# Attention with score products on half of the array, TensorE's steps written out, and finer weighing

### What does this kernel compute?

```python
def _L0_attn_ref(x, W_qkv, W_o):
    B, S, d_model = x.shape
    H, d_k = (16, 8)
    qkv = jnp.einsum('bsi,oi->bso', x, W_qkv)
    Q, K, V = jnp.split(qkv, 3, axis=-1)
    Q, K, V = (to_heads(Q), to_heads(K), to_heads(V))
    Q, K = (apply_rope(Q), apply_rope(K))
    scores = jnp.einsum('bhqd,bhkd->bhqk', Q, K) / jnp.sqrt(jnp.float32(d_k))
    causal = jnp.tril(jnp.ones((S, S), dtype=bool))
    scores = jnp.where(causal, scores, -jnp.inf)
    attn = jax.nn.softmax(scores, axis=-1)
    out = jnp.einsum('bhqk,bhkd->bhqd', attn, V)
    out = out.transpose(0, 2, 1, 3).reshape(B, S, d_model)
    return jnp.einsum('bsi,oi->bso', out, W_o)

x = L0_attn_x
x = x + 0.5 * _L0_ffn_ref(_layernorm(x, axis=-1), ...)
x = x + _L0_attn_ref(_layernorm(x, axis=-1), L0_attn_W_qkv, L0_attn_W_o)
...
```

### Which lines change?

Each stack now takes 64 rows of the contraction (48 for the pairs, 3 for the maxima): even heads lie on partitions 0 to 63 and odd heads on 64 to 127. `SCORES` swaps neighbouring entries of `FILLS`, so that unit j of the exponents and unit j of the scores are on opposite sides; their products, and then their masks, are issued in turn. A mask is two products of 64 columns over 64 rows, for all heads of a unit at once, where it was one of 128 columns over 128 rows for each head. The order of units goes by eight heads (`RING` is 22), the last unit of a ring holding four heads of one side. Every stack transfer is cut in two (24 instead of 12 for a half of the heads), and so is each transfer of maxima; the maxima of the next sequence's first half are sent before the first half's stacks instead of behind them. Only the rows of the keys' stacks above 32 in each half are filled with -1 ahead; the other fills of the stacks are gone. TensorE's program is written out for the 16 sequences where it was a loop over pairs of them. The values of four heads are weighed in three pieces (key tile 0, key tile 1, key tiles 2 and 3), each when its exponents are there, and the last piece of a sequence falls into the next one. Positions of the work between the units are shifted by a few units.

The diff, cut:

```diff
+    K_QK = len(PAIRS) * DH
     K_ALL = K_QK + 3
 
-    FILLS = [(w, (h,)) for w in range(2) for h in range(4)] + [(2, (0, 1)), (2, (2, 3)), (3, (0, 1, 2, 3))]
+    ROWS = P // 2
     GROUPS = H // 4
-    UNITS = GROUPS * len(FILLS)
+    HALF = H // 2
+    side_of = lambda h: h % 2
+    FILLS = ([(w, (h,)) for w in range(2) for h in range(4)] + [(2, (0, 2)), (2, (1, 3)), (3, (0, 2, 4, 6)), (3, (1, 3, 5, 7))]
+             + [(w, (h,)) for w in range(2) for h in range(4, 8)] + [(2, (4, 6)), (2, (5, 7))])
+    SCORES = [FILLS[l ^ 1] for l in range(len(FILLS))]
+    RING = len(FILLS)
...
+    W_AT = ((6, 10, 13), (17, 21, 23))
+    W_TILES = ((0,), (1,), (2, 3))
+    W_FILLS = ((4, 8, 12), (16, 20, 22))
+    WIDE = 10
     width_of = lambda w: (NT - w) * P
-    HALF = H // 2
-    RING = len(FILLS)
-    slot_of = lambda j: j % (2 * RING)
-
...
+    V_MAXIMA, V_LAST_O, V_NORM, V_OUT, V_Q, V_K, V_HALF, V_HALF_READ = 3, 5, 6, 10, 14, 17, 22, 26
...
-        qs = [sb(f"qs{k}", [K_ALL, H, N], BF16) for k in range(2)]
-        ks = [sb(f"ks{k}", [K_ALL, H, N], BF16) for k in range(2)]
+        qs = [sb(f"qs{k}", [P, H // 2, N], BF16) for k in range(2)]
+        ks = [sb(f"ks{k}", [P, H // 2, N], BF16) for k in range(2)]
...
+        probs = sb("probs", [P, RING, N])
         oT = sb("oT", [P, N])
...
-        BLOCKS = 2 * len(PAIRS)
+        BLOCKS = 2 * 2 * len(PAIRS)
...
                 for side, stacks in enumerate((qs, ks)):
                     for n, pair in enumerate(PAIRS):
-                        sp.dma_start(stacks[k][n * DH:(n + 1) * DH, f * HALF:(f + 1) * HALF, :],
-                                     parts[side][f * P // 2:(f + 1) * P // 2, pair[side], :]).then_inc(stack_in[f], 16)
+                        for r in range(2):
+                            at, of = r * ROWS + n * DH, f * ROWS + r * ROWS // 2
+                            sp.dma_start(stacks[k][at:at + DH, f * HALF // 2:(f + 1) * HALF // 2, :],
+                                         parts[side][of:of + ROWS // 2, pair[side], :]).then_inc(stack_in[f], 16)
 
             def maxima(f, k, n):
 
                 sp.wait_ge(mT_ready, n * 2 + (f + 1))
-                sp.dma_start(qs[k][K_QK:K_ALL, f * HALF:(f + 1) * HALF, :], mT[f][:, :]).then_inc(m_in[f], 16)
+                for r in range(2):
+                    sp.dma_start(qs[k][r * ROWS + K_QK:r * ROWS + K_ALL, f * HALF // 2:(f + 1) * HALF // 2, :],
+                                 mT[f][r * 3 * HALF // 2:(r + 1) * 3 * HALF // 2, :]).then_inc(m_in[f], 16)
 
             sp.wait_ge(stacks_set[0], 4)
             stack(0, 0, 1)
@@ -630,23 +641,25 @@
                 for k in range(2):
                     maxima(1, k, i * 2 + k)
                     for f in range(2):
+                        if f == 0:
+                            maxima(0, 1 - k, i * 2 + (k + 1))
                         sp.wait_ge(exp_psum, (i * 2 + k) * UNITS + (f + 1) * UNITS // 2)
                         stack(f, k, i * 2 + (k + 3))
-                        if f == 0:
-                            maxima(0, 1 - k, i * 2 + (k + 1))
...
-        def set_stacks(engine, k, stacks, values):
-
-            for stack, value in stacks:
-                engine.memset(stack[k][:, :, :], value).then_inc(stacks_set[k], 1)
-            if values:
-                engine.memset(v_aug[k][:, :, :, :], 0.0).then_inc(stacks_set[k], 1)
-                engine.drain()
-                engine.memset(v_aug[k][:, :, :, DH:DH + 1], 1.0).then_inc(stacks_set[k], 1)
+            sp.wait_ge(m_in[0], 32 * (NB + 1))
+            sp.wait_ge(m_in[1], 32 * NB)
+
+        def set_stacks(engine, k):
+
+            for r in range(2):
+                engine.memset(ks[k][r * ROWS + ROWS // 2:(r + 1) * ROWS, :, :], -1.0).then_inc(stacks_set[k], 1)
+
+        def set_values(engine, k):
+
+            engine.memset(v_aug[k][:, :, :, :], 0.0).then_inc(stacks_set[k], 1)
...
                         act.wait_ge(exp_psum, s * UNITS + (j + 1))
                         if j % RING == 0:
-                            act.wait_ge(pv_done, s * GROUPS + (g + 1))
-                        act.activation(probs[:, slot_of(j), 0:n], ps_exp[j % 2][:, 0:n], ACT.Exp,
+                            act.wait_ge(pv_done, s * GROUPS + (2 * f + 1))
+                        if j % RING == WIDE:
+                            act.wait_ge(pv_done, s * GROUPS + (2 * f + 2))
+                        act.activation(probs[:, j % RING, 0:n], ps_exp[j % 2][:, 0:n], ACT.Exp,
                                        scale=SCALE).then_inc(exp_ready, 1)
...
-            def score(k, n, j):
-
-                g, (w, heads) = j // RING, FILLS[j % RING]
-                qt, n_keys = NT - 1 - w, width_of(w)
+            def products(out, stationary, moving, k, rows, fill, base, tile_of, spread_of):
+
+                w, heads = fill
+                n, r = width_of(w), side_of(heads[0])
+                for a, hh in enumerate(heads):
+                    at = (base + hh) // 2
+                    last = pe.matmul(out[:, a * n:(a + 1) * n], stationary[k][r * ROWS:r * ROWS + rows, at, tile_of(w)],
+                                     moving[k][r * ROWS:r * ROWS + rows, at, spread_of(w)], start=(a == 0), stop=False)
+
+            def mask(out, table, fill, part, at):
+
+                w, heads = fill
+                n, r = width_of(w), side_of(heads[0])
+                tile = out[:, 0:len(heads) * n].rearrange("p (a c) -> p a c", c=n)[:, :, at:at + ROWS]
+                rows = slice(r * ROWS, (r + 1) * ROWS)
+                return pe.matmul(tile, table[rows, part, 0:P], along(table[rows, part, P:P + ROWS], 1, len(heads)),
+                                 start=False, stop=(part == 1))
+
+            last_tile = lambda w: slice((NT - 1 - w) * P, (NT - w) * P)
+            first_keys = lambda w: slice(0, width_of(w))
+            own_tile = lambda w: slice(w * P, (w + 1) * P)
+            later = lambda w: slice(w * P, N)
+
+            def score_free(n, j):
+
                 if not is_first(n):
                     pe.wait_ge(max_read, n * UNITS + (j + 1))
                 elif j >= 4:
                     pe.wait_ge(max_read, j - 1)
-                if j % (UNITS // 2) == 0:
-                    pe.wait_ge(stack_in[2 * j // UNITS], n * (16 * BLOCKS) + 16 * BLOCKS)
-                for a, hh in enumerate(heads):
-                    out = score_bank(n, j)[:, a * n_keys:(a + 1) * n_keys]
-                    pe.matmul(out, qs[k][0:K_QK, 4 * g + hh, qt * P:(qt + 1) * P],
-                              ks[k][0:K_QK, 4 * g + hh, 0:n_keys], start=True, stop=False)
-                    last = pe.matmul(out[:, qt * P:n_keys], ident_b[:, :], mask_qk[:, :], start=False, stop=True)
-                last.then_inc(score_psum, 1)
+                if j % RING == 0:
+                    pe.wait_ge(stack_in[j // RING], n * (16 * BLOCKS) + 16 * BLOCKS)
+
+            def score_products(k, n, j):
+
+                products(score_bank(n, j), qs, ks, k, K_QK, SCORES[j % RING], HALF * (j // RING), last_tile, first_keys)
+
+            def score_mask(n, j, part):
+
+                fill = SCORES[j % RING]
+                last = mask(score_bank(n, j), mask_qk, fill, part, width_of(fill[0]) - P + part * ROWS)
+                if part == 1:
+                    last.then_inc(score_psum, 1)
 
             def turn_maxima(f, n):
                 pe.wait_ge(mparts_ready, n * 2 + (f + 1))
...
-                for k in range(2):
-                    s = i * 2 + k
-
-                    def exponent(j):
-
-                        g, (kt, heads) = j // RING, FILLS[j % RING]
+            for s in range(NB):
+                k = s % 2
+
+                def exponent_free(j):
+
+                    pe.wait_ge(exp_ready, s * UNITS + (j + 1))
+                    if j % RING == 0:
+                        pe.wait_ge(m_in[j // RING], s * 32 + 32)
+
+                def exponent_products(j):
+
+                    products(ps_exp[j % 2], ks, qs, k, K_ALL, FILLS[j % RING], HALF * (j // RING), own_tile, later)
+
+                def exponent_mask(j, part):
+
+                    last = mask(ps_exp[j % 2], mask_kq, FILLS[j % RING], part, part * ROWS)
+                    if part == 1:
+                        last.then_inc(exp_psum, 1)
+
+                def weigh(of_s, g, piece):
+
+                    f, of = g // 2, g % 2
+                    pe.wait_ge(exp_ready, of_s * UNITS + (2 + f * RING + W_FILLS[of][piece]))
+                    if piece == 0:
+                        if g == 0:
+                            pe.wait_ge(v_ready, of_s + 1)
+                        pe.wait_ge(o_read, of_s * 4 + (g + 1))
+                    for kt in W_TILES[piece]:
                         n = width_of(kt)
-                        pe.wait_ge(exp_ready, s * UNITS + (j + 1))
-                        if j % (UNITS // 2) == 0:
-                            pe.wait_ge(m_in[2 * j // UNITS], s * 16 + 16)
-                        for a, hh in enumerate(heads):
```

(206 more changed lines are left out.)

22 lines of the change are left out of this document (11 added, 11 removed).

### What did one profiled run look like?

One profiled execution on the slowest core, in us unless ns is written; L12 is line 12 of the kernel. 1 busy time (PEld: TensorE's weight loads), 2 busy tenths in 40 slices (PEclk: granted clock), 3 DMA queues, 4 the chain that ended last, 5 costly groups with the idle time before them and its releaser, 6 DMA issues. The chain is left out here.

```text
span 2713.4 us, 50793 instructions
## 1 busy us (share of the span) xinstructions
PE 2259.9 (83%) x14828; PEld 1676.6 (62%) x14828; DVE 1959.7 (72%) x5225; ACT 1442.1 (53%) x2918; POOL 1277.1 (47%) x1094
## 2 busy tenths in 40 slices
PE   6568998899999997768997999569998789979990
PEld 5535555555555554657776777457777667768870
DVE  6666676667676765769886777368888698867775
ACT  4204455455554553657774666344544578656660
POOL 3352131222123212535874556457776277845671
PEclk8758999999999988889898999789999889989995
DMA  2022212212221222430114666311000111347756
GB/s 68 15 31 40 28 26 36 38 25 31 36 33 26 37 32 38 154 116 19 42 46 166 234 229 232 119 32 31 23 23 0 36 34 46 123 165 239 242 201 186
DMA packets 140590, 222.37 MB, mean 82 GB/s; under 512 B 21326, under 2 KB 100992, under 8 KB 129883
## 3 DMA queue, kind: packets, MB, share of 16 engines
q1 hardware_dynamic: 122203, 185.46, 25.4%
q0 software_dynamic: 18176, 34.14, 3.7%
HBM read 136.75 MB, written 57.32 MB: 72 GB/s over the span
## 5 line engine op out<-in xcount | busy, mean ns | idle before, releaser
L955 DVE TENSOR_REDUCE attn_rowmax<-psum 128x1 f32<-128x512 f32 (+3 forms) x748 | 457.3, 637 | 258.2 <-PE psum L796 255.1
L740 ACT ACTIVATE attn_probs<-psum 128x512 f32<-128x512 f32 (+1 forms) x704 | 384.9, 560 | 460.0 <-PE psum L859 449.8
L794 PE MATMUL psum<-attn_ks,attn_qs 72*128 72x512 bf16 (+3 forms) x1088 | 311.8, 322 | 32.8 <-DVE attn_rowmax L955 25.9
L857 PE MATMUL psum<-attn_qs,attn_ks 75*128 75x512 bf16 (+3 forms) x1024 | 288.1, 313 | 31.7 <-issue 19.3
L796 PE MATMUL psum<-attn_mask_qk,attn_ident_b 128*128 128x128 bf16 x1088 | 223.0, 230 | 0.0
L1293 POOL DMA_INDIRECT experts_answers<-ffn1a_y_rows,ffn1a_out_row x156 | 163.7, 1049 | 120.9 <-ACT ffn1a_y_rows L1363 80.8
L655 POOL TENSOR_TENSOR attn_rstd<-attn_var_eps,minus_half 128x4 f32<-128x4 f32 x18 | 18.3, 1018 | 422.5 <-DVE attn_var_eps L932 422.5
L1293 POOL DMA_INDIRECT experts_answers<-ffn1b_y_rows,ffn1b_out_row x156 | 163.9, 1051 | 111.5 <-ACT ffn1b_y_rows L1363 71.2
L859 PE MATMUL psum<-attn_mask_kq,attn_ident_b 128*128 128x128 bf16 x1024 | 205.1, 225 | 0.0
L794 PEld LDWEIGHTS psum<-attn_ks,attn_qs 72*128 72x128 bf16 x1088 | 111.9, 103 | 134.4 <-DVE attn_rowmax L955 83.0
L1661 DVE TENSOR_TENSOR ffn1a_hl<-ffn1a_h,ffn1a_hh 128x1024 fp32r<-128x1024 f32 x142 | 174.0, 1225 | 10.9 <-issue 0.4
(11 more groups left out here) (425 smaller groups left out, 6423.6 us busy)
## 6 DMA issues: line engine op xcount, KB each, us to landing
ffn1a_w_ring<-experts_packed SPq DMA_DIRECT2D x39, 1026.5 KB, 5.1
ffn1b_w_ring<-experts_packed SPq DMA_DIRECT2D x39, 1026.5 KB, 5.1
attn_qs<-attn_qparts SPq DMA_DIRECT2D x216, 64.0 KB
attn_ks<-attn_kparts SPq DMA_DIRECT2D x216, 64.0 KB
ffn1a_x_in<-experts_slots SPq DMA_DIRECT2D x39, 264.0 KB, 4.9
ffn1b_x_in<-experts_slots SPq DMA_DIRECT2D x39, 264.0 KB, 4.7
gla_answers<-experts_answers SPq DMA_DIRECT2D x32, 256.0 KB, 3.1
ffn1b_h<-experts_answers SPq DMA_DIRECT2D x16, 512.0 KB, 5.8
```

Of the source, the lines that this page charges most:

```text
L740: act.activation(probs[:, slot_of(j), 0:n], ps_exp[j % 2][:, 0:n], ACT.Exp, scale=SCALE).then_inc(exp_ready, 1)
L794: pe.matmul(out, qs[k][0:K_QK, 4 * g + hh, qt * P:(qt + 1) * P], ks[k][0:K_QK, 4 * g + hh, 0:n_keys], start=True, stop=False)
L857: pe.matmul(out, ks[k][:, 4 * g + hh, kt * P:(kt + 1) * P], qs[k][:, 4 * g + hh, kt * P:N], start=True, stop=False)
L955: dve.tensor_reduce(rowmax[:, NT - 1 - w, h:h + len(heads)], score_bank(n, j)[:, 0:len(heads) * width_of(w)].rearrange("p (a c) -> p a c", ...
```

### How fast was the old version?

| | |
|---|---|
| time, median of 3 runs | 2709.38 us (2708.05 to 2712.74) |
| the profiled execution's own time | 2715.44 us |
| span of its core | 2713.4 us |
| mean granted clock of TensorE | 0.908 |
| TensorE busy, matmuls / weight loads | 2259.9 us (83%) / 1676.6 us (62%) |
| VectorE busy | 1959.7 us (72%) |
| ScalarE busy | 1442.1 us (53%) |
| GpSimd busy | 1277.1 us (47%) |

### Did it help?

New time over old: 1.0334, so slower.

The kernel with the change takes 2796.53 us (median of 4 runs, 2792.45 to 2807.69), beside 2708.72 us before on the same chips: a ratio of 1.0334, 95% interval 1.0296 to 1.0373. It is slower by about 88 us, where 2568 us were forecast.

The account below looks back on a forecast made before the run. TensorE set the pace at 51.8 us a sequence; after the change SyncE's transfer cycle would, at 43 us. 8.8 us times 16 is 140 us less, giving 2568 us, range 2500 to 2650.

Parts of the forecast that it names:

- Step costs: TensorE, attention: steps repeating every 0.55 us, 24 us a sequence, become about 12 with halves side by side; 9 us removed net.
- The queue: SyncE: two stacks and four maxima transfers take 34 us a sequence; with landing and five units, a cycle of some 43 us.
- The gain that was booked in full: Attention stage: a sequence falls from 51.8 us to 43 us, 8.8 us times 16, 140 us less.
- VectorE's floor: VectorE, attention: its 36.5 us a sequence would nearly be the limit at 40 us, with no slack for hand-offs.
- The clock: TensorE, steady attention part: the clock, near full, could fall if TensorE idles more; no separate size, covered by the range.
- The way to the other side: TensorE: halves not side by side, products still 24 us, masks and loads add 1 to 2 us a sequence; slower, chance 0.10.
- The set-up: Before the attention stage's steady part: half the stack memory to fill may give another few us, at most 10.

### Why was the prediction wrong?

The main cause of the slower time is SyncE's queue. The change cuts each stack transfer in two, with the same bytes in all, and one transfer costs the queue 0.71 us for 32 KB where it cost 0.65 us for 64 KB; so the 24 transfers of half a sequence's stacks take 17.4 us instead of 7.85 us, and they start only after the maxima transfers. TensorE then waits some 6 us in every sequence for the first stack (24.3 us in 200), and its granted clock is at 0.50 for some 5 us behind it. With only half of the copies made, which leaves out small corrections to the scores but none of TensorE's work, the kernel took 2716.51 us instead of 2796.53: 80 of the 88 us. With the old order of maxima and stacks put back alone it took 2753.48 us. These two are not to be added; they shorten the same loop, once in its issues and once in its start. In the kernel before, cutting the transfers in two cost only 0.7% (2724.42 us), though half of the stacks then took 16.1 us of issues: there no wait of TensorE on a DMA came of it.

- **Step costs.** The prediction took a step of product and mask on TensorE from 0.55 us to about half, 9 us less in a sequence. Right: starts repeat every 0.29 us. With each matmul charged up to the next one's start, without the waits, products and masks took 29.4 us of a sequence before and 20.3 us in the kernel with half the copies (means of two sequences, 529.50 to 635.36 us and 525.24 to 631.04 us). That this is the forecast 9 us less is in part luck, since the prediction took them off 24 us and not off 29.4 us. With both units of a step on the same half of the array the kernel with half the copies took 3105.14 us.
- **The queue.** The prediction named the doubled issues as a new wait and priced them nearly right (34 us in a sequence for stacks and maxima, measured about 37). The step that failed is the one that closed the loop: it let unit 22 wait for the second maxima and added "landing and five units" for a cycle of some 43 us. The wait that ends last is that of unit 0 on the first stack, and from there the next maxima need 27 units, not five: 17.4 us of issues, 1.8 us of landing, 36.2 us for units 0 to 26 with all projections and the low clock among them, 1.7 us for the maxima, 57.1 us in all. A loop must be priced with every unit that stands in it, at the pace that these units have.
- **The gain that was booked in full.** The prediction subtracted the 9 us from the length of a sequence. This step failed as well: with the queue's wait away, a sequence took 52.9 us, as before the change (the prediction read 51.8 us from the count of row maxima), though products and masks were 9.1 us shorter. By the same counting of starts, the 9.1 us were given back as 4.1 us more of waits (4.7 to 8.8 us, now all on VectorE and ScalarE), 2.8 us more for weighing (9.2 to 12.0 us) and 2.2 us more for projections and transposes (9.5 to 11.7 us), whose number is unchanged. The clock, under 0.6 in 37 of 200 us where it was in 7, is no further term but stands inside these; I estimate its part at no more than 4 us of a sequence (30 us more in 200, half of it lost, 52.9 us long).
- **VectorE's floor.** The prediction warned that VectorE's 36.5 us leave "no slack for hand-offs", but put nothing for them into its 43 us. One hand-off is shown: while GpSimd splits queries and keys, three of the four small steps on the maxima take about 1 us instead of 0.19 us in every other sequence, and TensorE waits up to 2.9 us behind them. With GpSimd's splitting left out the kernel with half the copies took 2681.71 us, 35 us less. But two of these steps took 0.8 and 1.0 us in the kernel before already, where TensorE waited 0.6 us at most for the row maxima, and that kernel was not run without the splitting. So the missing gain is counted in the trace but not isolated by a run.
- **The clock.** The prediction left it in the range ("could fall if TensorE idles more"). It fell from 0.97 to 0.85 in the steady part. The range of 2500 to 2650 us did not hold it, since it was laid around 43 us a sequence.
- **The way to the other side.** It was put at halves that do not run side by side, 2735 us. They did run so; the loss came from the queue, which stood in the forecast only as a limit on the gain.
- **Parts not settled.** The finer weighing was not the cost: in one piece again, at the place of the third, the kernel with half the copies took 30 us more (2746.36 us). Writing the steps out was not run by itself. Its code loading shows no increase (111 instruction transfers after, 127 before, on the queue that carries most of them), and TensorE's wait of up to 2.7 us in each turn of the loop before, some 1.3 us a sequence, is not in the trace after. The set-up, put at up to 10 us less, brought the first row maximum 1.6 us forward (172.8 to 171.2 us). Why the clock falls as often as it does with only short waits stays open.

### What carries over to other kernels?

Where a change halves the size of transfers, count the issues on the queue that sends them, and follow the whole loop from the transfer to the unit that releases the next one, with every unit between at its measured pace. The Trainium skill, "DMA: Bandwidth & Descriptors", Rules for kernel authors, asks to coalesce many small transfers, since under 64 KB one pays mostly overhead; the trace agrees (0.71 us for 32 KB, 0.65 us for 64 KB). And a shorter stretch of work on the busiest engine is a gain only as far as the others can feed it and the rest of its work stays as it was: here 9 us of 53 were taken from TensorE's products, waits took 4 us of them back and its own other work the rest, and none was left at the end.

### What did the runs show that was not expected?

- TensorE busy 190.07 of 200 us ran at 0.59 of its clock, at the half level in 163 of 200 us, in the kernel with both units of a step on the same half; before the change, busy 180.96 us, it had 0.97. Which of the differences between the two sets the clock no run shows. The Trainium skill, "TensorE: Matmul & The Clock Gate", Part 1, says that the default state is throttled and that activity releases it. The trace agrees where the clock fell to 0.50 in a wait of 6.65 us; the 190.07 us at 0.59 show that here the busy time alone does not tell the clock.
- VectorE's subtractions on 128x32 elements took up to 1046 ns instead of 192 ns while GpSimd's splitting ran beside them, and 194 ns at most without it.
- Weighing in one piece, which saved 2.8 us of weighing in a sequence (12.0 to 9.2 us), made the kernel 30 us slower, with the clock at 0.82 instead of 0.89.
